# Self-attention: weighing the values for two units at a time, in odd units only

## What was changed

In odd units from 3 on, TensorE weighs units g - 3 and g - 2 one right after the other; in even units it weighs nothing. The last two units are weighed after the loop, as before.

```
 for g in range(len(UNITS)):
     for h, lot in enumerate(parts(g)):
         score(g, h)
         for i in lot:
             run_item(i)
-        if h == 1 and g >= 2:
+        if h == 1 and g % 2 and g >= 3:
+            weigh(g - 3)
             weigh(g - 2)
 for g in range(len(UNITS) - 2, len(UNITS)):
     weigh(g)
```

## What the kernel has to compute

```
qkv = _lin(_ln(x, ln1_g, ln1_b), attn_qkv_w, attn_qkv_b)
q, k, v = jnp.split(qkv, 3, axis=-1)
scores = jnp.einsum('bhqd,bhkd->bhqk', q, k) * scale      # causal mask: -inf above the diagonal
w = jax.nn.softmax(scores, axis=-1)
out = jnp.einsum('bhqk,bhkd->bhqd', w, v)
```

## Where the time went without the edit

| | |
|---|---|
| time before | 3974.0 us (3972.23 to 3974.22, 3 runs) |
| the profiled execution | 3971.98 us, span 3970.3 us |
| TensorE, VectorE, ScalarE, GpSimd busy, whole span | 91%, 50%, 34%, 31% |
| the same from 2300 to 2500 us, in the self-attention | 198.66, 131.67, 117.67, 101.65 us of 200 |
| granted TensorE clock in that stretch | 1.00 |
| exponential (L1567), mean of 1280 | 537 ns |
| weight loads of items (L1616) that waited for VectorE's L1529, 1540 to 2610 us | 43.8 us in 126 waits |

### Profiler output for the unedited kernel

One profiled execution on the slowest core, in us unless ns is written; L12 is line 12 of the kernel. 1 busy time (PEld: TensorE's weight loads), 2 busy tenths in 40 slices (PEclk: granted clock), 3 DMA queues, 4 the chain that ended last, 5 costly groups with the idle time before them and its releaser, 6 DMA issues. The chain is left out here.

```text
span 3970.3 us, 52485 instructions
## 1 busy us (share of the span) xinstructions
PE 3599.4 (91%) x18912; PEld 2580.9 (65%) x18912; DVE 1993.5 (50%) x4063; ACT 1360.2 (34%) x2464; POOL 1224.2 (31%) x745
## 2 busy tenths in 40 slices
PE   7984699999988988999999999967799669999999
PEld 5763488888876864455445544446576558888887
DVE  6885333333323227666666666526588443223332
ACT  4551211111113213555555555532455222111111
POOL 3434520000002101554454545465343544000000
PEclk9996799999998997999999999988899879999999
DMA  2118431111105554133223322136221653000000
GB/s 81 67 51 291 137 97 43 43 43 43 54 29 201 196 172 103 43 88 84 63 57 86 84 50 64 26 133 216 91 67 47 229 173 125 32 32 32 32 32 22
DMA packets 211998, 352.93 MB, mean 89 GB/s; under 512 B 27728, under 2 KB 45648, under 8 KB 211792
## 3 DMA queue, kind: packets, MB, share of 16 engines
q1 hardware_dynamic: 183376, 297.75, 24.2%
q10 hardware_dynamic: 28416, 52.44, 3.6%
HBM read 206.73 MB, written 142.86 MB: 88 GB/s over the span
## 5 line engine op out<-in xcount | busy, mean ns | idle before, releaser
L1567 ACT ACTIVATE sa_pt<-sa_sc 128x512 f32<-128x512 f32 (+3 forms) x1280 | 607.6, 537 | 500.2 <-PE sa_sc L1628 494.1
L440 DVE CAST ff_h_hi<-ff_act_out 128x512 fp32r<-128x512 f32 x256 | 144.0, 563 | 937.5 <-ACT ff_act_out L423 937.5
L423 ACT ACTIVATE ff_act_out<-ff_up,vector_columns 128x512 f32<-128x512 f32 x256 | 176.5, 689 | 1125.6 <-PE ff_up L79 1125.5
L1529 DVE TENSOR_REDUCE sa_part_max<-sa_mp 128x1 f32<-128x512 f32 x768 | 482.5, 683 | 155.9 <-PE sa_mp L1616 155.3
L1616 PE MATMUL sa_mp<-sa_ks,sa_qs 96*128 96x512 f32 (+3 forms) x1280 | 476.0, 391 | 38.3 <-DMA sa_qs<-qk 22.6
L1628 PE MATMUL sa_sc<-sa_qs,sa_ks 97*128 97x512 f32 (+3 forms) x1280 | 490.5, 402 | 6.2 <-ACT sa_pt L1567 5.9
L77 PE MATMUL ff_up<-ff_x_hi,ff_w_hi 128*128 128x512 f32 x1024 | 402.8, 393 | 41.5 <-POOL ff_w_lo L299 33.7
L1628 PEld LDWEIGHTS sa_sc<-sa_qs,sa_ks 97*128 97x128 f32 x1280 | 238.7, 190 | 294.3 <-ACT sa_pt L1567 152.5
L77 PE MATMUL ff_acc<-ff_w_hi,ff_h_hi 128*128 128x512 f32 x1024 | 402.3, 393 | 0.0
L79 PE MATMUL ff_up<-ff_x_hi,ff_w_lo 128*128 128x512 f32 x1024 | 402.3, 393 | 0.0
L78 PE MATMUL ff_up<-ff_x_lo,ff_w_hi 128*128 128x512 f32 x1024 | 401.8, 392 | 0.0
(11 more groups left out here) (165 smaller groups left out, 6147.2 us busy)
## 6 DMA issues: line engine op xcount, KB each, us to landing
sa_ks<-qk SPq DMA_DIRECT2D x93, 256.0 KB, 4.2
sa_qs<-qk SPq DMA_DIRECT2D x93, 256.0 KB, 4.6
att_t<-ca_att SPq DMA_DIRECT2D x64, 256.0 KB, 2.0
ff_x_raw<-norm_t SPq DMA_DIRECT2D x64, 256.0 KB, 5.9
ff_w_raw<-in_L_w SPq DMA_DIRECT2D x64, 256.0 KB, 2.7
qk<-qkv_hi SPq DMA_DIRECT2D x16, 1024.0 KB, 4.2
qk<-qkv_lo SPq DMA_DIRECT2D x16, 1024.0 KB, 6.5
pr_x_raw<-att_t SPq DMA_DIRECT2D x64, 256.0 KB, 3.2
```

The source lines that it names most:

```text
L423: act.activation(act_out[:, j % 2, :], up[:, j % 2, :], ACT.Gelu, bias=b1[:, j:j + 1]).then_inc(gelu_done, 1)
L440: dve.tensor_copy(h_hi[:, j % 4, :], act_out[:, j % 2, :]).then_inc(hi_done, 1)
L1529: dve.tensor_reduce(found, mp[:, i % MP, 0:width], AX_X, ALU.max).then_inc(item_read, 1)
L1567: act.activation(pt[:, g % PT, h, start:CH], sc[:, (g * HG + h) % SC, start:CH], ACT.Exp, scale=SCALE).then_inc(exp_done, 1)
```

## Measured

Change in run time: +0.63%.

| | time | against the kernel before |
|---|---|---|
| before | 3973.1 us (3971.0 to 3974.2) | |
| after | 3999.5 us (3992.1 to 4001.7) | 1.0063, 95% interval [1.0049, 1.0076] |

The change costs 26 us. A gain of 24 us had been forecast, in a range that ended at 3980 us.

The account below looks back on a forecast made before the run. The prediction took TensorE to set the pace, busy 198.66 of 200 us. Saved alternations of 48 us less 24 us of new waits made 24 us faster: 3950 us, range 3924 to 3980.

Parts of the forecast that it names:

- Where the kernel is bound: Self-attention, 2300 to 2500 us: TensorE sets the pace, busy 198.66 of 200 us at full granted clock.
- What the fewer alternations between full-width and 32-column matmuls save: TensorE's path: 160 of 320 alternations between full-width and 32-column matmuls vanish, 0.30 us each, 48 us at most.
- What the longer bursts cost: Weighing bursts of up to 3.5 instead of 1.8 us: 0.15 us of new wait per pair, 24 us.
- The fit: Between bursts: VectorE's five items, 3.4 us, plus about 0.4 us, just fit TensorE's 3.8 us on average.
- Which reader: After the burst: TensorE waits for VectorE where lots hold more items; ScalarE idles after 1.6 us of scores.
- The way to the other side: After 3.5 us bursts: VectorE's catching up costs over 0.30 us per pair, for instance 0.45, giving 3998 us; slower 0.16.
- That chunk ends and buffer reuse do not matter: Chunk ends: even unit counts, so a chunk's last unit is weighed where it was; six slots keep room; no change.

## Review

### Why the prediction was wrong

The change weighs two units in one go, and the forecast was the difference of two terms: what fewer changes between two shapes of matmul save, less what TensorE waits for the readers of PSUM after the longer burst of weighing. The readers are VectorE, which reduces the items to maxima (three banks), and ScalarE, which makes exponentials of the scores (three banks).

- Where the kernel is bound. Right as far as it went: TensorE's matmuls are busy 198.66 of 200 us in the self-attention before. But their records overlap and hide short waits. With VectorE reading only half of each item, and TensorE's work the same, the unchanged kernel became 47 us faster (3927.4 against 3974.5 us), 38 us of it between the first weighing and the last. VectorE, busy for 66% of the time, was in TensorE's way already.
- What the fewer alternations between full-width and 32-column matmuls save. Forecast: 0.30 us each, at most 48 us for 160 of them (strictly 159, as the last two units were weighed together already). The mechanism is right and the size nearly so: with both readers made to do half of their work, the change gains 39.5 us (3871.3 against 3910.8 us), 0.25 us per pair. The Trainium skill, page "TensorEngine Tiling (Array Packing)", section "Key Properties", says that a change of the tiling mode drains TensorE. The trace agrees that the step costs something: a weighing followed by a score takes 1.00 us, one followed by more matmuls of its own kind 0.88 us.
- What the longer bursts cost. This step failed: 0.15 us of new wait per pair, 24 us in all, had been estimated. In its place the runs show some 66 us, 0.41 us per pair: the measured loss of 26.4 us plus the 39.5 us that the same change gains when both readers are fast. Up to some 14 us of that can be TensorE's clock (last section). The fit had been made on the average: eight items between two bursts, three of them read during the burst, five left for 3.8 us. In the trace only half of the bursts (68 of 138) began with three unread items, and VectorE was idle for 1.64 of the 2.61 us of a mean burst. The scores and items between two bursts took 4.3 us on average, not 3.8; the same work had taken twice 2.1 us before the change. With both readers fast it takes 3.6 us in the changed kernel and twice 1.9 us in the one before. For instance, around a burst of 3.15 us VectorE stood idle for 2.91 us, until the first item after it was there; then it needed 0.62 us per item while TensorE brought one every 0.47 us, and once the banks were full an item started 0.43 us after the score before it, in place of 0.24. Waits of weight loads for VectorE's reduction rose from 126 to 393.
- Which reader. VectorE was named, rightly. With its readings halved the change gains 14.4 us instead of losing 26.4: 41 of the 66 us. With ScalarE's exponentials halved instead, it still loses 21.6 us. ScalarE had been given no cost. It has one as soon as VectorE is fast: halving the exponentials as well brings the other 25 us.
- The way to the other side. The prediction had told it: over 0.30 us of catching up per pair, for instance 0.45 us, gives 3998 us. Measured 3999.5 us. That the time fits within 2 us is partly luck, as saving and cost both came out smaller, 0.25 and 0.41 us. It was given a chance of 0.16, too little for a balance in which two terms of like size stood against each other and only one had been read from rows.
- That chunk ends and buffer reuse do not matter. No run speaks against it: with both readers fast the change keeps 39.5 of the 48 us, so by this count the later weighing costs at most 8.5 us.

The main cause of the outcome: by weighing two units in one go, TensorE gives VectorE no items for 2.6 us on average, twice as long as before, and then a double portion, and three PSUM banks are too few to even that out. TensorE waits for its readers, VectorE first, more than it saves in alternations: +26.4 us as built, -14.4 us with VectorE's readings halved and nothing else different, -39.5 us with ScalarE's halved too.

### What to carry to other kernels

Batching work of the busiest engine saves its switching cost, but it also makes a burst during which its consumers get nothing. Set the burst against what the ring of buffers holds in consumer time (here 3 x 0.68 = 2.0 us when all three are full, against bursts of 1.85 and 3.15 us), and compare the pace of refilling with the pace of reading after the burst, not busy shares of a long stretch: a consumer that is busy 66% of the time can still set the pace between bursts. When two terms of like size stand against each other, the one that is only estimated decides; a run with the consumer made cheaper prices it.

### What was not expected of the hardware

In the changed kernel TensorE's granted clock fell to half (1.2 instead of 2.4 GHz) for 3.4 us at a time, in the middle of the self-attention, though TensorE was hardly idle before. Busy time by stretches of the changed kernel (PE, PEld, DVE, ACT, POOL, granted clock, DMA share, GB/s), and its timeline in the second of these stretches:

```profile
1740.00:1751.50 11.50, 10.98 (x57) 5.61 (x55) 9.72 (x25) 7.11 (x15) 7.84 (x6) 1.00 0.18 60
1751.50:1754.90 3.40, 3.40 (x17) 0.94 (x21) 1.15 (x7) 0.10 (x1) 0.00 (x0) 0.50 0.00 0
```

```profile
1751.97 3.36 PE L1646 MATMUL sa_out<-sa_pt,sa_v 128*32 128x512 f32 x16
```

In the 11.5 us before it TensorE counts as busy for 10.98 us, while its weight loads waited 13 times for VectorE's readings, at most 0.4 us each; then sixteen matmuls of a double weighing take 3.36 us, 1.92 us at full clock. The profiled execution of the changed kernel has three such falls between 1540 and 2600 us and a fourth at 2628.7 us, just before the last weighing; that of the kernel before has none. Four falls cost at most 4 x 1.7 = 7 us.

The clock is not the whole loss: this execution took 3992.1 us at a mean granted clock of 0.951, against 3972.0 us at 0.950 in the one before the change, so 20 us are lost at the same mean clock, at least 13 of them outside the falls. Three further executions of the changed kernel, 3999.0 to 4001.7 us, had mean granted clocks of 0.946 to 0.948, and no trace of them is kept. So the clock may make up to about half of the 26 us (an estimate: 7 us in the falls and 7 us from the profiled execution to the median). The changed kernel with halved exponentials has four falls too, the one with halved items has one of 6.8 us, and their partners have none; with both readers halved neither has any during the weighing. No run tells whether the waits before a fall bring it about.
